# Pool's order in the last two token tiles of a nearest-row search

## The diff under test

POOL's list from the end of tile 6 on becomes: `first_of(4)`, `products_of(5)`, `gather_pair(6)`, `index_of(5)`, `own_row(5)`, `products_of(6)`, `index_of(6)`, `first_of(5)`, `own_row(6)`, `gather_pair(7)`, `first_of(6)`. So `products_of(5)` goes from behind to ahead of the gather for tile 6, and `index_of(5)` and `own_row(5)` go ahead of `products_of(6)`. No instruction is added or removed, and the lists of the other engines are as before.

```diff
-            for i in range(1, NT):
+            for i in range(1, SEARCHED + 1):
                 if i >= 2:
                     products_of(i - 2)
-                if i - 1 < SEARCHED:
-                    gather_chunk(i - 1)
-                else:
-                    products_of(i - 1)
+                gather_chunk(i - 1)
                 if i >= 2:
                     index_of(i - 2)
                     own_row(i - 2)
-                if i - 1 < SEARCHED:
-                    gather_pair(i - 1)
-                else:
-                    index_of(i - 1)
+                gather_pair(i - 1)
                 if i >= 2:
                     first_of(i - 2)
-                if i == NT - 1:
-                    own_row(i - 1)
-                if i >= SEARCHED:
-                    gather_pair(i)
+            products_of(NT - 3)
+            gather_pair(NT - 2)
+            index_of(NT - 3)
+            own_row(NT - 3)
+            products_of(NT - 2)
+            index_of(NT - 2)
+            first_of(NT - 3)
+            own_row(NT - 2)
+            gather_pair(NT - 1)
             first_of(NT - 2)
```

## The program it belongs to

```python
qp = jnp.einsum('bld,ed->ble', q, Wq)          # q = layernorm(x), 1024 tokens
scores = jnp.einsum('bld,bmd->blm', qp, kv)    # kv: 6404 rows
idx = jnp.argmax(scores, axis=-1)              # best row of each token
mem = jnp.take_along_axis(kv, idx[..., None], axis=1)
...                                            # attention over mem, then
x = x + tanh(g) * attention                    # 2 hidden layers, router, experts
```

## The kernel as it stood

| | |
|---|---|
| median of three runs | 341.89 us (341.35, 341.89, 344.01) |
| the profiled execution | 342.29 us, of which the span from the first to the last instruction is 340.5 us |
| PE busy | 300.6 us (88% of the span) |
| DVE busy | 191.9 us (56%) |
| ACT busy | 152.8 us (45%) |
| POOL busy | 79.0 us (23%) |
| mean granted clock of PE | 0.968 |

### Its profile

One profiled execution on the slowest core, in us unless ns is written; L12 is line 12 of the kernel. 1 busy time (PEld: TensorE's weight loads), 2 busy tenths in 40 slices (PEclk: granted clock), 3 DMA queues, 4 the chain that ended last, 5 costly groups with the idle time before them and its releaser, 6 DMA issues.

```text
span 340.5 us, 5269 instructions
## 1 busy us (share of the span) xinstructions
PE 300.6 (88%) x1781; PEld 212.0 (62%) x1781; DVE 191.9 (56%) x652; ACT 152.8 (45%) x328; POOL 79.0 (23%) x162
## 2 busy tenths in 40 slices
PE   6899978999987766869999999999989998878994
PEld 2688968999986323546666665564434443357993
DVE  4584454766888778896778877220111205815443
ACT  1665532554542003555675766877313311035640
POOL 4872134555545422000000000100005000153100
PEclk9999997999997998997999999999999997899999
DMA  7999645556300000000000000100001000021002
GB/s 241 361 352 323 203 154 154 202 205 222 88 24 10 15 9 18 1 4 0 4 4 1 6 0 3 36 2 2 0 2 37 0 0 2 0 47 17 15 3 62
DMA packets 18459, 24.09 MB, mean 71 GB/s; under 512 B 2120, under 2 KB 14986, under 8 KB 18426
## 3 DMA queue, kind: packets, MB, share of 16 engines
q1 hardware_dynamic: 16836, 20.39, 17.8%
q0 software_dynamic: 1184, 3.14, 4.0%
q10 hardware_dynamic: 406, 0.16, 0.2%
HBM read 12.62 MB, written 10.93 MB: 69 GB/s over the span
## 4 chain that ended last, share of the span: by engine, by line
PE 56%; DVE 15%; DMA 10%; issue 8%; POOL 5%; ACT 4%; SPq 1%; POOLq 0%; DVEq 0%; ACTq 0%
PE ps L1370 8%; PE ps L1475 7%; PE ps L1419 7%; PE ps L1451 5%; PE ps L1593 3%; PE ps L1318 3%; DMA pair<-in_ctx_dram,at 3%; PE ps L1320 3%; PE ps L1319 3%; PE ps L1599 2%; PE ps L1622 2%; DMA kd_blk<-m_rows,chunk_row 2%; PE ps L1365 2%; DVE kv_nat L1034 2%; DMA kv_nat<-in_ctx_dram 2%
## 5 line engine op out<-in xcount | busy, mean ns | idle before, releaser
L759 ACT ACTIVATE kv_nat<-ps 128x512 f32<-128x512 f32 x96 | 52.2, 596 | 26.5 <-PE ps L1475 26.3
L1318 PE MATMUL ps<-shared,q_hi 128*128 128x400 f32 (+1 forms) x128 | 47.3, 369 | 2.3 <-DVE best L893 1.5
L667 ACT ACTIVATE gain<-ps 128x400 f32<-128x400 f32 (+1 forms) x64 | 32.4, 506 | 33.3 <-PE ps L1320 32.9
L893 DVE CUSTOM_DVE_ANT_0 kv_nat<-ps,gain 128x400 f32<-128x400 f32 (+1 forms) x64 | 36.0, 572 | 19.5 <-PE ps L1320 17.2
L1319 PE MATMUL ps<-shared,q_hi 128*128 128x400 f32 (+1 forms) x128 | 45.1, 353 | 0.0
L1320 PE MATMUL ps<-shared,q_lo 128*128 128x400 f32 (+1 forms) x128 | 45.1, 352 | 0.0
L1046 DVE TENSOR_REDUCE mx<-ps 128x2 f32<-128x768 f32 x42 | 38.9, 953 | 7.0 <-PE ps L1451 6.2
L1475 PE MATMUL ps<-q_rows,k_blk 128*128 128x256 f32 x192 | 35.7, 303 | 0.0
L1475 PEld LDWEIGHTS ps<-q_rows,k_blk 128*128 128x128 f32 x192 | 29.1, 195 | 5.3 <-ACT kv_nat L759 4.6
L1419 PE MATMUL ps<-kv_nat,v_ext 128*32 128x256 f32 x384 | 31.1, 396 | 0.2 <-ACT kv_nat L759 0.2
L579 POOL TENSOR_TENSOR rstd<-var_eps,minus_half 128x4 f32<-128x4 f32 x2 | 2.1, 1033 | 123.9 <-DVE var_eps L1077 123.9
(11 more groups left out here) (288 smaller groups left out, 489.2 us busy)
## 6 DMA issues: line engine op xcount, KB each, us to landing
m_rows<-kv_nat SPq DMA_DIRECT2D x48, 201.0 KB, 2.6
kv_nat<-in_ctx_dram SPq DMA_DIRECT2D x5, 640.0 KB, 9.5
ew_sb<-in_L_ffn_eW_dram SPq DMA_DIRECT2D x1, 2048.0 KB, 13.1
rw_sb<-in_L_ffn_rW_dram SPq DMA_DIRECT2D x1, 1024.0 KB, 7.3
x_sb<-in_x_dram SPq DMA_DIRECT2D x2, 256.0 KB, 3.4
xn_rows<-xn SPq DMA_DIRECT2D x2, 256.0 KB, 2.3
out_dram<-fin SPq DMA_DIRECT2D x4, 128.0 KB, 1.9
rw_sb<-in_L_ffn_rW_dram SPq DMA_DIRECT2D x1, 256.0 KB, 6.6
```

The source lines that it names most:

```text
L667: act.activation(gain[:, m % 3, 0:end - start], ps[:, b:b + end - start], ACT.Relu).then_inc(s_rl, 1)
L759: act.activation(probs[:, u % 2, b * HB:(b + 1) * HB, :], bank(4 + n % 2), ACT.Exp, scale=SCALE).then_inc(s_ex, 1)
L893: dve.tensor_tensor_reduce(out=m_all[b2][:, start:end], in0=ps[:, b:b + end - start], in1=gain[:, m % 3, 0:end - start], scale=1.0, scalar ...
L1318: pe.matmul(o, q_h, hi, start=True, stop=False)
```

## Expected

The prediction took POOL's order around tile 7 to bound the kernel, with DVE and PE waiting on it. Gains of 1.59 us at chunk 6 and 0.35 at chunk 7 made 1.94 us, so 340.0 us, range 338.1 to 342.2.

## Timing with the edit

The edit saved 0.55% of the run time.

The changed kernel took 341.16 us (median of 20 runs, 338.43 to 343.30), the kernel before 342.45 us (20 runs, 339.77 to 345.89). The two medians lie 1.3 us apart. The ratio estimated from the single runs is 0.9945, with a 95% interval of 0.9922 to 0.9967, so the changed kernel is 0.3 to 0.8% faster, 1.9 us in the middle. The forecast was 340.0 us and 1.9 us less.

The account below looks back on a forecast made before the run.

Parts of the forecast that it names:

- DVE's for the products of tile 5: Tile 7, DVE at chunk 2: 1.39 us of standing; dot_of(5) would start at 100.73 instead of 102.20.
- PE's for the diagonal: PE at index_row(5) in tile 7: the stop of 2.22 us for POOL's diagonal goes to nothing.
- The wait of DVE at chunk 5: DVE at dot_of(6): a new wait of 0.77 us, as products_of(6) now stand behind own_row(5).
- The cover of 1.5 us ahead of the last gather: POOL at the gather for tile 7: own_row(6) ends at 109.4, the gather waits for DVE until 110.9.
- Ahead of PE's diagonal: PE's index_row(5): tile 5's diagonal is there 0.4 us before PE wants it.
- Ahead of the gather for tile 6: POOL: the moved products of tile 5 end at 98.9, the gather starts at 100.09, 1.2 us of cover.
- The 0.35 us at chunk 7: DVE at chunk 7: its wait for PE goes, as PE's matmuls are issued by 105.7; another 0.35 us gained.
- the 0.56 us of "issue" ahead of the gather: POOL ahead of the gather for tile 6: 0.56 us, cited as an example of an extra hop the trace doesn't show.
- rival B: Around tile 7: the saved waits come back, no change, 341.5 to 342.3 us; chance 0.12.
- C: POOL at tile 5's pair: landing very late, kernel slower, 343.9 us for a landing at 8.3 us; chance 0.04.
- A: PE's clock after the search: one low stretch more or fewer on the chain, 341.7 or 338.3 us; chance 0.26.
- D: DVE at chunk 5: the new 0.77 us wait doesn't arise, gain 2.7 us, 339.2 us; inside the forecast's 0.58.

Follow-up runs that it names:

- e3: The changed kernel with products_of(6) put ahead of own_row(5), behind index_of(5): stretch 10.94 us, ratio to the kernel before 0.9909.
- e8: Second run of the changed kernel with products_of(6) put ahead of own_row(5): stretch 10.94 us, ratio to the kernel before 0.9905.
- e4: The changed kernel with two zero fills on POOL between products_of(5) and the gather for tile 6, holding it 3.3 us: stretch 13.91 us, ratio to before 1.0011.
- e10: The changed kernel with one zero fill on POOL between products_of(5) and the gather for tile 6, holding it 1.4 us: stretch 12.03 us, ratio to before 0.9978.
- e11: The kernel before with one tiny zero fill on POOL directly behind the gather for tile 6: stretch 13.11 us, one execution.
- e5: The kernel before with one more POOL wait, for tile 5's pair, ahead of the gather for tile 6: stretch 14.08 us, ratio to before 0.9993.
- e6: The kernel before with one small zero fill on POOL ahead of the gather for tile 6: stretch 14.09 us, ratio to before 0.9983.
- e9: The kernel before with a zero fill of 1.8 us on idle POOL ahead of the gather for tile 6: stretch 13.41 us, ratio to before 1.0013.
- e1: The kernel before with only products_of(5) moved ahead of the gather for tile 6: stretch 12.57 us, ratio to before 0.9956.
- e7: The changed kernel, unaltered, measured a second time: stretch 11.44 us, ratio to the kernel before 0.9922.

## Looking back

### Why the prediction was right, point by point

All times here are from chunk 0's start on DVE, which takes out the 1.32 us by which the two profiles differ before it.

| step | predicted | measured |
|---|---|---|
| gather for tile 6 starts | 0.85 | 0.35 |
| `dot_of(5)` starts | 1.49 | 1.49 |
| chunk 3 | 2.02 | 2.13 |
| diagonal of tile 5 ready | 3.54 | 3.30 |
| PE's `index_row(5)` | 4.01 | 4.04 |
| `own_row(5)` starts | 4.88 | 4.81 |
| DVE ready for `dot_of(6)` | 5.62 | 5.82 |
| `dot_of(6)` starts | 6.39 | 6.27 |
| chunk 6 | 6.60 | 6.48 |
| chunk 7 | 8.25 | 8.03 |
| gather for tile 7 | 11.70 | 11.48 |

**What it removes.** Both waits went as forecast, DVE's for the products of tile 5 and PE's for the diagonal. The diagonal is 0.74 us ahead of PE instead of 0.4, because 0.50 us of the gather's lag went; part of that was lost again to a wait of 0.35 us for DVE's sum inside `index_of(5)`. The forecast had that wait at nothing, with the later gather.

**What it adds.** The wait of DVE at chunk 5 was put at 0.77 us and measured 0.45. DVE came later than by my rows, 0.11 us of it at chunk 3, and POOL came 0.12 us earlier. The rest is a matter of counting: the forecast went from start to start, and an instruction that doesn't wait starts some 0.08 us before the one ahead of it ends. From start to start the wait is 0.54 us (6.27 − 2.13 − 3.60), and so much e3 takes away. e3 and e8 show the cause to be the one named, `own_row(5)` ahead of the products of tile 6, since the swap takes the wait away and nothing else.

**What it leaves covered.** The cover of 1.5 us ahead of the last gather is 1.41 us in the profile, PE's new idle ahead of `index_row(6)` is 1.50 us instead of 1.9 and costs nothing, the filler matmuls end before they are wanted, and the part behind the gather has its length (227.6 and 227.3 us). Two covers came out otherwise. Ahead of PE's diagonal it was 0.85 us by e4 and e10, against 0.4 in the forecast. Ahead of the gather for tile 6 it was put at 1.2 us, but that gather starts 0.50 us sooner, and of the 0.62 us that lie between the products and it 0.28 are its lag: the products could come only some 0.3 us later.

**The sum.** 1.94 us forecast, 2.16 us in the stretch. The 0.2 us more come in at `dot_of(6)` (0.12) and between chunks 6 and 7 (1.55 us instead of the 1.65 I carried over from the earlier trace rows, for the same reason of counting). The sum holds more than waits, however. The 0.35 us at chunk 7 were there because PE ran its last matmuls at the lower clock; in e11, where it didn't, chunk 7 follows 1.57 us behind chunk 6 without a wait. By that kernel the waits alone are 1.63 us and the forecast was 0.3 us too high for them. In the totals it is 1.9 us with an interval of 1.1 to 2.7, and 2.7 us in the second measurement (1.6 to 3.7). The stretch of before's order is itself not one number: e5, e6, e9 and e11, which differ from before by one wait or one small or covered operation, measured 14.08, 14.09, 13.41 and 13.11 us.

**What was right by luck.** That the totals give 1.9 us like the forecast is closer than they can tell, by their interval. And the profile that I worked from had the fall of the clock in tile 7; from one like that of e11 the same working would have come to less. I also treated the chain as if only the two named waits were in it. e1 showed that it would have misled me on half of the change: by the same reasoning I expected 0.0 to 0.3 us from moving the products alone, and it gave 1.07 us. The step that failed there is the 0.56 us of "issue" ahead of the gather, which the prediction mentions under rival B only as a thing that could make it worse, and the lower clock behind the stop, which the prediction read in the rows but whose loss it took for a fixed part of the wait.

**The rivals.** B (the saved waits come back) and C (tile 5's pair too late) did not happen; e4 shows that C would. The prediction put the limit at 6.3 us from issue to landing; by the profile after it is 3.0 for the landing, 0.3 ahead of the gather, 0.85 and 2.16, also 6.3 us, but only because the cover that was put too high and the terms that were put too low cancel. A (the clock moves the time) shows in the single runs. The 20 runs of the changed kernel go from 338.43 us at a mean granted clock of 0.980 to 343.30 at 0.962, with a correlation of −0.72 between clock and time. That is a spread of 4.9 us with one program, more than twice the effect. That is why the profile of one run may not be set against that of another as a whole. In the profile after there is a low stretch at nearly the same part of the program as in the earlier trace rows: 154.00 there is 41.1 us behind the gather for tile 7, and 150.00 here 40.6:

```profile
150.00:152.00 2.00, 2.00 (x9) 1.93 (x9) 1.47 (x2) 1.08 (x2) 0.00 (x0) 0.50 0.00 0
```

e7 is the same program in another execution. It has none there, and is low at 130, where the profile after has 1.00 again:

```profile
130.00:132.00 2.00, 1.94 (x6) 0.78 (x4) 1.93 (x8) 0.46 (x2) 0.00 (x0) 0.50 0.03 8
...
150.00:152.00 2.00, 1.77 (x13) 1.40 (x11) 1.95 (x3) 1.13 (x3) 0.00 (x0) 1.00 0.00 0
```

The Trainium skill (TensorE: Matmul & The Clock Gate, part 1) says that the chip's watch on activity does not restart with the kernel; by that rule one program can be slowed in other places from run to run. The two profiles of the changed kernel agree with it, with 0.50 against 1.00 at 150 to 152 us; e3 and e8, one program too, were low at the same places.

D (the new wait doesn't arise) is what e3 makes: with its swap the gain is 2.70 us, and the prediction said 2.7.

### What to carry to other kernels

When several engines pass work round in a ring, look for the instruction that stands ahead of one that is ready while its own operand is not, on each engine's list, and count what is queued behind it. Here three positions in a list of eleven were worth 2.2 us in the profiles, 1.6 of it waits, and one more swap, found by asking which wait the change itself made, another 0.5 us. Measure such a change between two marks inside the profile rather than by totals, whose spread from run to run was twice as large, and look at the granted clock between them as well.

### What the runs showed of the hardware that I had not expected

- A gather on POOL's queue started 0.78 to 0.81 us behind its index in six kernels and 0.27 to 0.29 us in all other cases in which it waited for one, with the same instruction and the same operands. The late ones are those in which the index wait stands directly behind another wait and has a row of its own in the sequencer. A wait on the earlier gather, an operation behind and POOL's idle time (3.0 or 1.14 us) made no difference. The cause is not shown; it would take a kernel in which only the wait of `first_of(4)` is moved.
- After a stop of PE of the same length (2.2 us) the granted clock fell to 0.5 in four profiles of six (before, e5, e6 and e9, but not e11 and e4), and after shorter stops in none of eight. Chunks 6 and 7 then cost DVE up to 0.9 us more (e6 against e11). A stop on PE may so cost more than its own length.
